# Block ends without GpSimd's drain, and one store moved ahead, in a transformer of two attentions and two feed-forward stages

**Profiler page.** One profiled execution on the slowest core, in us unless ns is written; L12 is line 12 of the kernel. 1 busy time (PEld: TensorE's weight loads), 2 busy tenths in 40 slices (PEclk: granted clock), 3 DMA queues, 4 the chain that ended last, 5 costly groups with the idle time before them and its releaser, 6 DMA issues. The chain is left out here.

```text
span 2310.6 us, 62128 instructions
## 1 busy us (share of the span) xinstructions
PE 2171.5 (94%) x17346; PEld 1741.3 (75%) x17347; DVE 1613.0 (70%) x4230; ACT 1300.2 (56%) x2974; POOL 1104.0 (48%) x1440
## 2 busy tenths in 40 slices
PE   7999999969999999993999999999997999999997
PEld 4555555549998888872788888888876999888886
DVE  7999999946764544442888887888885685444443
ACT  5999999945233222321777777877884433322222
POOL 5888888642435556653222221222104163555564
PEclk9999999979999999996999999999997999999999
DMA  4777777743644454337533343333313355445433
GB/s 125 190 188 188 189 196 196 182 137 118 177 168 106 105 129 83 55 49 195 156 101 102 92 104 97 101 100 100 80 33 115 114 178 170 105 106 131 82 53 43
DMA packets 305705, 285.14 MB, mean 123 GB/s; under 512 B 33042, under 2 KB 269842, under 8 KB 303442
## 3 DMA queue, kind: packets, MB, share of 16 engines
q1 hardware_dynamic: 268498, 221.75, 34.9%
q0 software_dynamic: 27264, 37.46, 10.1%
q10 hardware_dynamic: 9760, 23.60, 2.9%
HBM read 166.99 MB, written 99.18 MB: 115 GB/s over the span
## 5 line engine op out<-in xcount | busy, mean ns | idle before, releaser
L2444 PE MATMUL f_bank<-f_ring,f_late_r 128*128 x1704 | 458.1, 404 | 3.8 <-issue 3.7
L1213 DVE CUSTOM_DVE_ANT_0 ab_e_t<-ab_s,ab_toep 128x512 f32<-128x512 f32 x512 | 348.2, 685 | 80.1 <-PE ab_s L1339 70.4
L435 ACT ACTIVATE aa_e_t<-aa_s,aa_neg_max 128x512 f32<-128x512 f32 x512 | 349.9, 709 | 32.9 <-DVE aa_neg_max L512 32.5
L1118 ACT ACTIVATE ab_e_t<-ab_e_t,ab_neg_max 128x512 f32<-128x512 f32 x512 | 346.9, 718 | 13.1 <-DVE ab_neg_max L1213 13.1
L512 DVE TENSOR_REDUCE aa_neg_max<-aa_s 128x1 f32<-128x512 f32 x512 | 333.3, 678 | 21.0 <-PE aa_s L640 19.0
L2444 PEld LDWEIGHTS f_bank<-f_ring,f_late_r 128*128 128x128 f32 x1704 | 300.2, 188 | 60.7 <-issue 8.0
L1347 PE MATMUL ab_et<-ab_ident_r,ab_e_t 128*128 128x128 f32 x2048 | 316.1, 277 | 4.7 <-ACT ab_e_t L1118 2.8
L1980 ACT ACTIVATE f_gate<-f_bank 128x512 f32<-128x512 f32 x142 | 84.9, 598 | 355.9 <-PE f_bank L2444 355.9
L2265 DVE TENSOR_TENSOR f_hid_T_low<-f_bank,f_hid_T_high 128x512 fp32r<-128x512 f32 x142 | 98.2, 691 | 263.7 <-ACT f_hid_T_high L1991 263.7
L1347 PEld LDWEIGHTS ab_et<-ab_ident_r,ab_e_t 128*128 128x128 f32 x2048 | 237.6, 141 | 59.2 <-issue 27.1
L1339 PE MATMUL ab_s<-ab_k_T,ab_q_apart 128*128 128x512 f32 x512 | 246.2, 482 | 23.3 <-DMA ab_k_T<-queries_and_keys 19.8
(11 more groups left out here) (248 smaller groups left out, 4413.4 us busy)
## 6 DMA issues: line engine op xcount, KB each, us to landing
aa_k_T<-aa_qk_T SPq DMA_DIRECT2D x128, 128.0 KB, 2.5
experts_up<-aa_w_split SPq DMA_DIRECT2D x32, 512.0 KB, 3.5
f_ring<-experts_up SPq DMA_DIRECT2D x32, 512.0 KB, 5.5
ab_q_apart<-queries_and_keys SPq DMA_DIRECT2D x248, 64.0 KB, 2.3
ab_k_T<-queries_and_keys SPq DMA_DIRECT2D x120, 128.0 KB, 2.9
queries_and_keys<-ab_hl_T SPq DMA_DIRECT2D x112, 128.0 KB, 2.5
f_ring<-experts_up ACTq DMA_DIRECT2D x6, 2048.0 KB, 8.2
token_rows<-f_xn_all SPq DMA_DIRECT2D x16, 518.0 KB, 9.0
```

What stands on the lines that cost most here:

```text
L435: nc.scalar.activation(e_t[:, g, e, :], S[e][:], ACT.Exp, bias=shift, scale=-1.0, accum_out=den[:, g, e:e + 1]).then_inc(exp_done, 1)
L1118: nc.scalar.activation(e_t[:, q, :], e_t[:, q, :], ACT.Exp, bias=neg_max[:, q:q + 1], scale=-1.0)\
L1213: nc.vector.tensor_tensor_reduce(out=e_t[:, s % 8, :], in0=S[(k * 16 + s) % 3][:], in1=toep[:, s, at:at + SEQ], scale=1.0, scalar=3.0e38, ...
L2444: last = nc.tensor.matmul(bank[:], x_T_parts[x_part][:, p, k, :], ring[:, slot, up_weights(k, w_part, col)], start=x_part + w_part + k == ...
```

**Timings so far.**

| | before |
|---|---|
| time, median of 3 runs | 2301.72 us (2301.2 to 2304.89) |
| the profiled execution's own time | 2312.32 us |
| its span | 2310.6 us |
| attention A: start to the first instruction of the next stage | 0 to 485.3 us |
| first feed-forward stage | 485.3 to 1050.1 us |
| attention B | 1050.1 to 1747.3 us |
| second feed-forward stage | 1747.3 to 2310.6 us |
| busy share of the span: TensorE, VectorE, ScalarE, GpSimd | 94%, 70%, 56%, 48% |

**Reference program.**

```python
x = L0_attn_a_X_embed                      # (8, 512, 256)
x = x + attn_a(layernorm(x), ...)          # 16 heads; the values are scaled by row sums of the softmax
x = x + ffn(layernorm(x), ...)             # a shared expert and the top 2 of 8 routed ones
x = x + attn_b(layernorm(x), ...)          # 16 heads with a relative position bias
x = x + ffn(layernorm(x), ...)             # the same feed-forward weights again
...
    h = silu(einsum('td,edf->tef', xf, We1)) * einsum('td,edf->tef', xf, We3)
    routed = einsum('tef,efd,te->td', h, We2, w)
    out = (shared + routed) / (N_SHARED + TOP_K)
```

**Patch.** All three blocks in the source (attention A, attention B, and the feed-forward stage, which is used twice) are opened with `no_gpsimd_drain=True`: the barrier at their end is made by semaphores alone, and GpSimd does not empty its transfer queue in it. In attention A, the stores of the last piece of split weights are issued before the last tile's transfers and its two last row stores, not behind them.

```diff
@@ build_attention_a
-        block = ctx.enter_context(nc.Block())
+        block = ctx.enter_context(nc.Block(no_gpsimd_drain=True))
@@ build_attention_a, SyncE's program
             run(sp, step)
+            store_split(TILES - 1, 1, TILES // 2 - 1)
             post_loads(TILES - 1, 1, TILES // 2 - 1)
             store_y(TILES - 2, 0, TILES // 2 - 1)
             store_y(TILES - 1, 1, TILES // 2 - 1)
             sp.wait_ge(blanks_filled, 16 * len(token_rows))
             sp.wait_ge(ext_stored, 16 * TILES)
-            store_split(TILES - 1, 1, TILES // 2 - 1)
             for p in range(2):
                 sp.wait_ge(split_stored[p], 2 * 16 * (TILES // 2))
                 sp.wait_ge(y_stored[p], 16 * (TILES // 2))
                 sp.wait_ge(v_stored[p], 16 * (TILES // 2))
```

**Forecast.** The prediction took the end of attention A and both feed-forward stages' ends, where all engines wait for one, to set the price. With one drain's gain lost, 2.3 + 4.3 = 6.6 us off gave 2295 us, between 2289.5 and 2300.5.

**Outcome.** The kernel now needs 0.7% less time.

| | before | after |
|---|---|---|
| time, median | 2302.16 us (2301.2 to 2304.89, 4 runs) | 2286.58 us (2281.69 to 2288.76, 4 runs) |
| ratio, 95% interval | | 0.993 (0.9913 to 0.9947) |
| span of the profiled execution | 2310.6 us | 2284.9 us |
| end of attention A: start of the last VectorE output to the next stage | 6.24 us | 3.66 us |
| end of the first feed-forward stage: last addition issued to the next stage | 8.57 us | 4.14 us |

The kernel became 15.6 us faster. The four ends give 26.9 - 16.05 = 10.85 us of it (the two that reach to the end of the span are good to 0.05 us). The two spans differ by more, 25.7 us; the profiled execution of before took 2312.32 us, 10 us more than its median, so this pair of traces can't be read as one sum.

The account below looks back on a forecast made before the run.

Parts of the forecast that it names:

- one of the two is lost: Feed-forward stages' ends: of two removable 4.3 us drains, one likely comes back at attention B's semaphore clearing, leaving 4.3 us gain.
- work that is owed: GpSimd's 4.31 us drain after issued transfers may be a debt paid later, perhaps before attention B clears its semaphores.
- The store: End of attention A: issuing the last split weights' stores earlier removes SyncE's 2.6 us wait, counted as 2.3 us.
- some delay of the row sums behind the weights: End of attention A: row sums may queue behind 768 KB of weights, costing at most 0.7 us.
- the prediction's own largest gain: Attention A's end and both feed-forward drains removed in full: 2.3 + 8.6 = 10.9 us at most, about 2291 us.

**Why the prediction was wrong.**

**The direction was right, the sum too small.** The prediction was 2295 us (2289.5 to 2300.5), a gain of 6.6 us by its sum; measured were 2286.58 us, 15.6 us less than before.

**Main cause of the outcome.** At the end of each feed-forward stage all engines stood still while GpSimd drained for 4.31 us, and that exposed time is the main part of what the change takes away: the two ends went from 8.57 and 8.49 us to 4.14 us each, 8.8 us together. With GpSimd kept busy for 4.16 us in the drain's place, and nothing else changed back, the kernel took 2302.16 us against 2302.39 us for the kernel before (ratio 0.9998, 0.9985 to 1.0012): the gain is gone with the time, though GpSimd still doesn't drain. Without the drain in the feed-forward blocks alone, the kernel gained 10.4 us between the medians (ratio 0.9953, 0.9933 to 0.9973).

**The step that failed: "one of the two is lost".** The prediction took the drain for work that is owed, and expected it to be paid at the drain before attention B clears its semaphores, where every engine waits: 4.3 us back. The first half was right, the second wrong. The work is owed: with the drain left out of the feed-forward blocks alone, the drain at the end of attention B's block grew from 0.84 to 5.11 us. But it was collected by a block's end, where all but 0.35 us of it hid behind SyncE's store, and not by the drain before the clearing, which took 0.28 us in the changed kernel. And as the change leaves the emptying out of every block, no later row collects it; attention B's end only got longer by 0.5 us (3.60 to 4.11), which was not foreseen. After the last stage nothing was paid either: the span ends 4.14 us after the last addition's issue, against 8.49 us in the kernel before. This step is 4.3 of the 9 us by which the forecast gain was too small; the cause of the rest is open, as said below.

**The store.** Predicted 2.3 us: the wait of 2.6 us, less some delay of the row sums behind the weights, for which 0.7 us was the most and no row was given. The end of attention A went from 6.24 to 3.66 us, 2.6 us, and the delay was 0.1 us at most. With the store moved alone that end took 3.58 us; the time, 2306.02 us against 2309.07 (ratio 0.9986, 0.997 to 1.0003), is too coarse to show it.

**The sum as it should have been.** The end of attention A, the two ends of the feed-forward stages and the longer end of attention B make 2.58 + 4.43 + 4.35 - 0.51 = 10.85 us by the traces, 2291.3 us. That would have been inside the range, so the failed step alone does not put the measured time outside.

**What is left, and open.** The measured 15.6 us are 4.7 us more than these four ends of stages give, and the 14.2 us of a second set of runs of the same two kernels are 3.3 us more. The first interval (0.9913 to 0.9947) leaves out 10.85 us (ratio 0.9953); the second (0.9912 to 0.9954) holds it at its edge. But in a second pair of traces the spans differ by 10.1 us, where the ends differ by 10.8: there nothing is left over. Two causes were put to the test and found no support in the times: that an unemptied queue makes other parts shorter (with GpSimd kept busy in the drain's place the queue stays unemptied and the gain is gone), and that time at a stage's end weighs some 1.5 times itself. With 4.16 us of work on GpSimd at each end of a feed-forward stage the kernel took 0.9998 times the time of before, and with twice that 1.002 times, 5 us more (0 to 10) for 8 us more at the ends. What the traces show is that a stage's inside varies by as much: the same changed kernel needed 200.4 us in one execution and 206.6 us in another from the first feed-forward stage's start to its first addition; in the second TensorE's granted clock fell at one place, in the first it did not. Such falls were fewer in the traces without the attention blocks' drains (three of eight stages) than in those with them (seven of eight), and attention B was 0.5 to 4.4 us shorter in all traces where the stage ahead of it did not drain. That either accounts for the excess is not shown.

**The range.** Its lower end, 2289.5 us, lay only 1.3 us below the prediction's own largest gain. That was too narrow for the kernel's own scatter: the runs of before went from 2301.06 to 2314.75 us on one chip.

**What to carry to other kernels.**

Where an engine that issues its own transfers is the last to come to a barrier, look for the drain in its sequencer's rows: they are not counted as busy, and 4.31 us stood there twice with every engine waiting. Before counting on it, find who does the left-out work next; here it moved to the next block's drain (0.84 to 5.11 us), where another engine's wait covered all but 0.35 us of it, and it showed nowhere when that drain was left out too. GpSimd had waited for its last transfer by a semaphore of its own before both of these drains. A store that is only waited for at the end can go out as soon as its data is ready, into a wait that its queue has anyway: here that was 2.6 us.

**What the runs showed of the hardware that was not expected.**

- GpSimd's drain after indirect transfers took the same 4309 to 4311 ns in three traces, twice in each, right after the last transfer had landed, and 4.27 us even when it came 690 us later: it is not the time that the transfers need. The Trainium skill, on the page "Perfetto Trace Analysis" (section "Sequencer-only Instruction (DRAIN, etc)"), says that the profile shows such an instruction only from the moment that its semaphores are satisfied to the end of its execution. By that the 4.31 us are execution and no wait for a semaphore, and the constant length agrees. Such a row can still hold waiting for the engine's own work: the drain of 0.84 us at the end of attention B's block, in the kernel before, ran beside GpSimd's last instruction of 0.72 us.
- Two drains of the same engine are not alike: the one at a block's end emptied the queue (5.11 us), the one before the semaphores' clearing, with the same queue not emptied, took 0.28 us in two traces, and 0.19 and 0.13 us where GpSimd had been kept busy at the stages' ends, against 0.15 us with the queue emptied.
- TensorE's granted clock fell from 1.00 to 0.66 in the mean of a 10 us stretch around whose start TensorE was idle for 2.81 us; in another execution of the same kernel, with 0.78 us of idle time at the same place, it stayed at 1.00, and the part up to the first addition was 6.2 us shorter. The levels behind that mean are 1.2 and 2.4 GHz. The Trainium skill, on the page "TensorE: Matmul & The Clock Gate" (section "What's actually happening"), says that the clock is set by how busy TensorE has lately been; the traces agree with that much.
